# Graph attention with neighbour lists on one core: all half-item records gathered at once, early loads from another queue, and the join of two partial results spread over three steps

## The edit

In the half-item stage the record loads of SP are gone. One indirect DMA gathers the records of all half items to a tile with one item in each partition, DVE copies the two fields out as floats, PE transposes them, and DVE copies the results to tiles that are kept (`rec_k`, `rec_none`); only then the first key/value gather is issued. Every third item POOL copies three index columns to `pick`, from which the gathers take their indices. In each step of that stage POOL now copies the mask words of item i+4 first and gathers item i+5 after that; it was the other way round. At the end of the first stage the early weight loads are issued by POOL, not ACT, and three of the six zeroings no longer wait for `kv_out[1]`. In the last stage the join is split in three (`maxima`, `weigh`, `divide`) over hidden steps 0, 1 and 2, where it had steps 1 and 2, with the wait for the store just before `divide`; the first group's partial results are loaded through three queues, and its join comes ahead of one weight split.

```diff
@@ -287,6 +286,11 @@
             pool.dma_start(*kv_rows(NG - 2)).then_inc(late_out, 16)
             pool.wait_ge(late_out, 16 * 3)
 
+            pool.wait_ge(kv_done, NG * 2 * TG)
+            for dst, src in early:
+                pool.dma_start(dst, src).then_inc(early_in, 16)
+            pool.wait_ge(early_in, 16 * len(early))
+
         @block.tensor
         def _(pe):
             PASSES = ((0, 0), (1, 0), (0, 1))
...
@@ -308,14 +312,14 @@
                 pe.wait_ge(past_done, 1)
                 if n >= 2:
                     pe.wait_ge(tile_read, n - 1)
-                out = l_ps[:, 1 - n % 2, 0:hi - lo]
+                out = l_ps[0:HMAX if kind == "half_rec" else P, 1 - n % 2, 0:hi - lo]
                 ends = past[:, 1 + lo:1 + hi]
                 if kind == "rec":
                     mm = pe.matmul(out, odd_of[:, :], ends, start=True, stop=True)
                 elif kind == "half_tile":
                     mm = pe.matmul(out, ones[0:T - 1, :], half_past[0][0:T - 1, :], start=True, stop=True)
                 elif kind == "half_rec":
-                    mm = pe.matmul(out, size_of[:, :], half_past[1], start=True, stop=True)
+                    mm = pe.matmul(out, half_past[1], end[:, 3:4], start=True, stop=True)
                 else:
                     mm = pe.matmul(out, ones[0:T - 1, :], ends[0:T - 1, :], start=True, stop=kind == "tile")
                     if kind == "reset":
...
@@ -399,9 +403,10 @@
             def items(n):
                 kind, lo, hi = JOBS[n]
                 to, scale = {"tile": (it_tile, float(WORDS)), "reset": (it_reset, -RESET), "rec": (it_rec, float(P)),
-                             "half_tile": (half_tile, float(WORDS)), "half_rec": (half_rec, float(P))}[kind]
+                             "half_tile": (half_tile, float(WORDS)), "half_rec": (half_rec, 1.0)}[kind]
                 act.wait_ge(tile_sum, n + 1)
-                act.activation(to[:, lo:hi], l_ps[:, 1 - n % 2, 0:hi - lo], ACT.Copy, scale=scale).then_inc(tile_read, 1)
+                rows = slice(0, HMAX if kind == "half_rec" else P)
+                act.activation(to[rows, lo:hi], l_ps[rows, 1 - n % 2, 0:hi - lo], ACT.Copy, scale=scale).then_inc(tile_read, 1)
 
             def evicted(n):
 
...
@@ -448,18 +453,18 @@
                 group(g)
             for n in range(len(PAST_READ), len(JOBS)):
                 items(n)
-            for dst, src in early:
-                act.dma_start(dst, src).then_inc(early_in, 16)
+
+            act.wait_ge(counted, 1)
+            act.wait_ge(zeros_set, 1)
+            act.wait_ge(late_out, 16 * 3)
             for b in range(2):
                 act.wait_ge(q_out[b], stored(b))
-                act.wait_ge(kv_out[b], stored(b))
-            act.wait_ge(late_out, 16 * 3)
-            act.wait_ge(counted, 1)
-            act.wait_ge(zeros_set, 1)
-            for buffer in zero:
+            act.wait_ge(kv_out[0], stored(0))
+            for n, buffer in enumerate(zero):
+                if n == len(zero) // 2:
+                    act.wait_ge(kv_out[1], stored(1))
                 act.activation(buffer, zeros[:, :].unsqueeze(2).broadcast_to([P, CK, KVX]), ACT.Copy).then_inc(zero_set, 1)
             act.wait_ge(zero_set, len(zero))
-            act.wait_ge(early_in, 16 * len(early))
 
         @block.vector
         def _(dve):
...
@@ -723,7 +727,15 @@
         ident_b = sb("ident_b", [P, P], BF16)
         which = sb("which", [P, QT], I32)
         R2, R3 = 2, 3
-        rec = ring("rec", NB, [P, CK * REC], I32)
+        rec = [] if alone else ring("rec", NB, [P, CK * REC], I32)
+        if alone:
+
+            rows = sb("rows", [HMAX, P, REC], I32)
+            rows_f = sb("rows_f", [HMAX, REC, P])
+            rec_k = sb("rec_k", [P, HMAX], I32)
+            rec_none = sb("rec_none", [P, HMAX])
+            PICK = NB // 2
+            pick = sb("pick", [P, NB], I32)
         qT = ring("qT", R3, [P, HP, QT])
         words = ring("words", R3, [P, CK, WORDS], I32)
         hits = sb("hits", [P, CK, QT], I32)
...
@@ -828,20 +843,23 @@
                 load_q(it.ahead(Q_AHEAD))
                 if it.reused(1) and it.b % SET == 0:
                     store(Item(it.k - 1 if it.b == 0 else it.k, NB - 1 if it.b == 0 else it.b - 1))
-                load_rec(it.ahead(REC_AHEAD))
+                if not alone:
+                    load_rec(it.ahead(REC_AHEAD))
                 if isinstance(it.i, int) and it.i < len(spread):
                     dst, src = spread[it.i]
                     sp.dma_start(dst, src).then_inc(spread_in, 16)
 
             for b in range(NB):
-                load_rec(Item(0, b))
+                if not alone:
+                    load_rec(Item(0, b))
                 if b == 1:
                     sp.dma_start(ident[:, :], ident_in).then_inc(const_in, 16)
                     sp.dma_start(which[:, :], which_in).then_inc(const_in, 16)
                 if b < Q_AHEAD:
                     load_q(Item(0, b))
-            for b in range(NB, REC_AHEAD):
-                load_rec(Item(0, b))
+            if not alone:
+                for b in range(NB, REC_AHEAD):
+                    load_rec(Item(0, b))
             each_step(sp, step, count)
             last = sp.value_load(count_of[1], min_val=1, max_val=most - 1)
             store(Item(last, NB - 1))
...
@@ -864,11 +882,16 @@
 
             def load_kv(it):
 
-                wait_alone(pool, passed, (rec_in[it.b], it.uses))
+                if not alone:
+                    wait_alone(pool, passed, (rec_in[it.b], it.uses))
+                elif it.b % PICK == 0:
+                    pool.tensor_copy(pick[:, it.b:it.b + PICK], rec_k[:, bass.ds(it.i, PICK)]).then_inc(pick_done, 1)
+                    wait_alone(pool, passed, (pick_done, it.k * (NB // PICK) + (it.b // PICK + 1)))
                 if it.reused(NB):
                     wait_alone(pool, passed, (pv_done, (it.i - NB + 1) * U))
+                index = lambda c: pick[:, it.b:it.b + 1] if alone else rec[it.b][:, c * REC + REC_K:c * REC + REC_K + 1]
                 for c in range(CK):
-                    gather(kv[it.b][:, c, :].bitcast(I32), kv_tab.bitcast(I32), rec[it.b][:, c * REC + REC_K:c * REC + REC_K + 1],
+                    gather(kv[it.b][:, c, :].bitcast(I32), kv_tab.bitcast(I32), index(c),
                            bounds_check=N - 1, oob_is_err=False).then_inc(kv_in[it.b], 16)
 
             def take_words(it):
...
@@ -880,10 +903,18 @@
                 pool.tensor_copy(words[it.b % R3][:, :, :], kv[it.b][:, 0:CK, bass.ds(KVW + tile, WORDS)].bitcast(I32)).then_inc(words_done, 1)
 
             def step(it):
-                load_kv(it.ahead(KV_AHEAD))
-                take_words(it.ahead(WORDS_AHEAD))
+                if alone:
+                    take_words(it.ahead(WORDS_AHEAD))
+                    load_kv(it.ahead(KV_AHEAD))
+                else:
+                    load_kv(it.ahead(KV_AHEAD))
+                    take_words(it.ahead(WORDS_AHEAD))
 
             assert WORDS_AHEAD == KV_AHEAD - 1
+            if alone:
+                gather(rows[:, :, :].rearrange("n p r -> n (p r)"), rec_tab.rearrange("(n p) r -> n (p r)", p=P), it_rec[0:HMAX, 0:1],
+                       bounds_check=BLOCKS * CHUNKS - 1, oob_is_err=False).then_inc(rows_in, 16)
+                pool.wait_ge(recs_done, 2)
             for b in range(KV_AHEAD):
                 load_kv(Item(0, b))
                 if b >= 2:
...
@@ -968,6 +999,11 @@
                 scores(it.ahead(2))
                 values(it)
 
+            if alone:
+                pe.wait_ge(rows_done, REC)
+                for n in range(REC):
+                    pe.transpose(tr_ps[:, n * P:n * P + HMAX], rows_f[:, n, :], ident[0:HMAX, 0:HMAX]).then_inc(rows_turned, 1)
+                pe.wait_ge(recs_done, REC)
             for b in range(3):
                 for u in range(TU):
                     keysT(Item(0, b), u)
...
@@ -1049,12 +1085,15 @@
                                       words[it.b % R3][:, c, :].unsqueeze(1).unsqueeze(3).broadcast_to([P, 8, WORDS, 4]),
                                       which[:, :].rearrange("p (i w n) -> p i w n", w=WORDS, n=4), ALU.bitwise_and).then_inc(chain, 1)
                 dve.wait_ge(chain, at + CK)
-                dve.wait_ge(rec_in[it.b], it.uses)
+                if not alone:
+                    dve.wait_ge(rec_in[it.b], it.uses)
                 if it.reused(R2):
                     dve.wait_ge(s_done, it.i - R2 + 1)
+                none = lambda c: rec_none[:, bass.ds(it.i, 1)] if alone else \
+                    rec[it.b][:, c * REC + REC_NONE:c * REC + REC_NONE + 1].bitcast(F32)
                 for c in range(CK):
                     dve.tensor_scalar(maskT[it.b % R2][:, c, :, :], hits[:, c, :].unsqueeze(1).broadcast_to([P, 2, QT]),
-                                      0.0, rec[it.b][:, c * REC + REC_NONE:c * REC + REC_NONE + 1].bitcast(F32),
```

(78 more changed lines are left out.)

## The computation

```python
mask = adj.astype(jnp.float32) + jnp.eye(n, dtype=jnp.float32)
q = (h @ Wq.T + bq).reshape(n, N_HEADS, D_K)
k = (h @ Wk.T + bk).reshape(n, N_HEADS, D_K)
v = (h @ Wv.T + bv).reshape(n, N_HEADS, D_K)
scores = jnp.einsum('nhd,mhd->hnm', q, k) / jnp.sqrt(jnp.float32(D_K))
scores = jnp.where(mask[None, :, :] == 0, jnp.float32(-1000000000.0), scores)
attn = jax.nn.softmax(scores, axis=-1)
ctx = jnp.einsum('hnm,mhd->nhd', attn, v).reshape(n, D_MODEL)
attn_out = ctx @ Wo.T + bo
h1 = _layer_norm(h + attn_out, ln1_g, ln1_b)
ff = jax.nn.relu(h1 @ W1.T + b1) @ W2.T + b2
h2 = _layer_norm(h1 + ff, ln2_g, ln2_b)
```

## Baseline

| | us |
|---|---|
| median of 3 runs | 2020.84 (2014.95 to 2022.04) |
| profiled execution, its own time | 2020.06 |
| its span | 2018.4 |
| PE matmul busy | 1834.0 (91%) |
| DVE / ACT / POOL busy | 1310.0 / 945.0 / 439.0 |

### One profiled run, no edit

How to read it: one execution, slowest core, us unless ns; L and a number is a source line. 1 busy time by engine, 2 the same in 40 slices (tenths; PEclk the granted TensorE clock), 3 DMA queues, 4 the chain that set the end, 5 groups by cost and what they waited for, 6 DMA issues and landing times. The chain is left out here.

```text
span 2018.4 us, 52549 instructions
## 1 busy us (share of the span) xinstructions
PE 1834.0 (91%) x16528; PEld 1522.7 (75%) x16528; DVE 1310.0 (65%) x3367; ACT 945.0 (47%) x2141; POOL 439.0 (22%) x559
## 2 busy tenths in 40 slices
PE   5999994599999999997876499999999999999997
PEld 4777773477777787775665388888888888888886
DVE  6998866367777777775555665555555666555553
ACT  3222223367777788775665343333333333333331
POOL 0244340334444454444333000000000000000000
PEclk9999997699999999998899699999999999999999
DMA  9999937799899888993565211111111111111100
GB/s 366 389 398 397 368 119 280 257 302 309 290 316 304 288 278 291 304 306 118 162 203 157 66 33 43 40 36 42 37 37 35 39 42 42 42 42 42 32 10 21
DMA packets 178528, 347.40 MB, mean 172 GB/s; under 512 B 49078, under 2 KB 114886, under 8 KB 169760
## 3 DMA queue, kind: packets, MB, share of 16 engines
q0 software_dynamic: 46560, 153.11, 23.3%
q1 hardware_dynamic: 114304, 157.55, 22.9%
q10 hardware_dynamic: 17600, 35.96, 4.9%
HBM read 314.94 MB, written 60.31 MB: 186 GB/s over the span
## 5 line engine op out<-in xcount | busy, mean ns | idle before, releaser
L1303 PE MATMUL ff_hid_ps<-ff_hT,ff_high 128*128 128x256 f32 x2048 | 375.0, 283 | 1.7 <-DVE ff_hT L1491 1.7
L862 POOL DMA_INDIRECT kv<-kv_tab,att_rec x297 | 300.4, 1012 | 306.3 <-issue 122.1
L1303 PEld LDWEIGHTS ff_hid_ps<-ff_hT,ff_high 128*128 128x128 f32 x2048 | 322.4, 189 | 9.2 <-DVE ff_hT L1491 2.1
L1319 PE MATMUL ff_w_ps<-ff_high,ff_hid 128*128 128x512 f32 x1024 | 322.9, 396 | 0.0
L1384 ACT ACTIVATE it_tile<-ff_hid_ps,ff_b 128x256 f32<-128x256 f32 x256 | 107.6, 472 | 437.2 <-PE ff_hid_ps L1303 437.2
L1303 PE MATMUL ff_hid_ps<-ff_hT,rest_w1T 128*128 128x256 f32 x1024 | 290.2, 283 | 0.0
L987 ACT ACTIVATE att_kT<-att_tr_ps 128x512 f32<-128x512 f32 x291 | 176.3, 606 | 220.5 <-PE att_tr_ps L910 220.4
L910 PE MATMUL att_tr_ps<-att_ident,kv 128*128 128x128 f32 x1164 | 194.8, 291 | 79.3 <-DMA kv<-kv_tab,att_rec 62.9
L1539 DVE TENSOR_TENSOR ff_hid<-it_tile,ff_hid 128x512 fp32r<-128x512 f32 x128 | 88.4, 690 | 256.7 <-ACT ff_hid L1387 253.6
L1065 DVE TENSOR_REDUCE att_gmax<-att_s_ps 128x4 f32<-128x1024 f32 (+1 forms) x166 | 179.9, 1083 | 101.4 <-PE att_s_ps L932 70.5
L1001 ACT ACTIVATE att_s<-att_s_ps,att_negm 128x256 f32<-128x256 f32 (+1 forms) x656 | 241.8, 475 | 0.0
(11 more groups left out here) (257 smaller groups left out, 2657.3 us busy)
## 6 DMA issues: line engine op xcount, KB each, us to landing
qkv_adj<-in_adj_tab SPq DMA_DIRECT2D x64, 1024.0 KB, 9.8
att_qT<-q_tab SPq DMA_DIRECT2D x168, 128.0 KB, 2.7
ctx_items<-att_left SPq DMA_DIRECT2D x120, 132.0 KB
kv_tab<-qkv_kv ACTq DMA_DIRECT2D x6, 2056.0 KB, 24.8
qkv_x<-in_xT ACTq DMA_DIRECT2D x8, 1024.0 KB, 14.5
it_reset<-in_x SPq DMA_DIRECT2D x16, 512.0 KB, 3.4
it_rec<-ctx_items SPq DMA_DIRECT2D x62, 132.0 KB, 2.7
ff_half<-ctx_items SPq DMA_DIRECT2D x62, 132.0 KB, 2.7
```

The lines of the kernel that those rows point to most:

```text
L862: return pool.indirect_dma_start(out=out, out_offset=None, in_=src, in_offset=bass.IndirectOffsetOnAxis(ap=index.bitcast(U32), axis=0), ** ...
L1303: mm = pe.matmul(hid_ps[:, n % 2, j * RF:(j + 1) * RF], part(1, k)[:, i, f * P:(f + 1) * P], hT[l][:, i, :], start=(i, l, k) == todo[0], s ...
L1319: mm = pe.matmul(w2_ps[:, t, :], hid[l][:, n % RING, j * RF + t * P:j * RF + (t + 1) * P], part(2, k)[:, n * FB + j, :], start=start, stop ...
```

## Measured

New time over old: 1.0438, so slower.

The changed kernel took 2108.58 us (median; 2106.59 to 2108.84), the kernel before 2020.89 us: ratio 1.0438, 95% interval 1.0417 to 1.0459. In the profiled executions the span grew from 2018.4 to 2107.2 us, by 88.8 us.

A forecast was written before the change was run, and what follows sets the result against it. The prediction took the half-item stage to decide, with its gathers going one at a time. Its terms summed as 2020.8 + 67 + 4 - 11 - 4 - 2 = 2075 us, range 2030 to 2110 us.

The forecast's parts named there:

- The cost of a serial gather: Half-item stage: each gather issued only after the one before landed; an item 4.7 us against 3.1, 67 us more over 42.
- Its reason for the middle: Half-item stage: removing record loads, which compete for the DMA engines, should keep an item at 4.7 us within 4.1 to 5.3.
- The other terms: Outside the serial gathers: +4 us for gathering records first, -11 steady join, -4 first join, -2 earlier zeroing.
- The 2006 us named for the gains alone: Half-item stage: gathers land within 2.5 us of issue, serial order fits 3.1 us an item; chance of faster 0.12.
- All records gathered first: Before the first key/value gather: gathering, transposing and copying all records should cost another 4 us.
- The join over three steps: Steady feed-forward: weights worked out ahead of the store's end remove nearly all PE waits for the join, 11 us less.
- The first join: Start of the last stage: with three load queues and one split moved, it comes about 4 us earlier.
- The earlier zeroing: Zeroing at the end of the first stage, done earlier: worth about 2 us.

## Looking back

### Why the prediction was right in direction, and where its sum missed

The prediction was 2075 us, 2030 to 2110; measured were 2108.6 us, inside the range by 1.4 us. The main cause is as predicted: in the half-item stage GpSimd copies item i+4's mask words, which waits for that item's gather to land, before it issues the gather of item i+5, so gathers of key and value rows go one at a time. With the old order put back in the changed kernel, all else kept, the time went from 2108.6 to 2006.5 us; with the new order alone put into the kernel before, one run took 96.6 us more than that kernel's median. The profiled spans differ by 101.7 us in the one case and by 101.9 us in the other. Copying the words of item i+3 instead, still ahead of the gather, took 2006.6 us, so it is the number of gathers under way that counts, not which call comes first.

**The cost of a serial gather was too small by nearly 1 us; this is the step that missed.** The prediction gave a half item 4.1 to 5.3 us and took 4.7; 35 gathers of the changed kernel stand 5.68 us apart. Its reason for the middle was that without the record loads a gather would land sooner. It hardly does: the median from issue to landing is 4.4 us in the changed kernel and 4.5 us with the new order alone, where the records are still loaded. Nor is the landing mostly a matter of load: the DMA engines were busy only 0.34 of the time here, and with the old order put back, two gathers under way and the engines busy 0.64, the median was 4.8 us. From a gather's issue to the start of the copy that waits for it are 4.6 us on average; the copy takes 0.2 us, and the gap to the next issue is 0.7 us, or 1.1 us each third time, when the index columns are copied, where 0.4 was estimated. From the first gather to the last store the stage took 90.1 us more, and 6.7 us more from there to the next stage: 96.8 us, not 67.

**That the time still fell into the range is in part luck.** Counted as the prediction counts, 42 items at 5.68 instead of 3.1 us are 108 us more, and its sum would be 2116 us, above the range; even its highest cost, 5.3 us, gives only 2100 us. But 3.1 us was read from one stretch of 20 us; over the stage the gathers of the kernel before stand 3.33 us apart, which took part of the miss back: 42 times the difference of 2.35 us is 99 us, near the 96.8 us measured. The other terms come to 13 us less, and with the old order put back the span is 12.9 us shorter than before (2005.5 against 2018.4), though the terms were not each right, as the paragraphs below show. The 2006 us named for the gains alone is not what these terms give, which is 2007.8 us.

The Trainium skill ("DMA: Bandwidth & Descriptors", section "Anatomy of one DMA — SWDGE (gpsimd) path") states a fixed part of about 2.0 us beside bytes over 436 GB/s for a DMA issued by GpSimd. At 106 GB/s and 3.4 items in 20 us an item moves about 0.62 MB, of which 0.26 MB are its queries and its result, so a gather brings about 0.36 MB. The estimate by the Trainium skill's figures is then 2.8 us. The trace has a median of 4.4 us from issue to landing, 3.4 us of it after the issuing instruction ends: longer than the estimate either way, and the measurement decides. The trace agrees that the larger part is not the bytes: at the 419 GB/s that the DMA engines moved from 345 to 350 us, 0.36 MB is an estimated 0.9 us.

**The end of the stage was overlooked.** GpSimd gathers five items ahead, past the end of the list, and the stage ends when those gathers are in: from the issue of the last one to the first DVE instruction of the next stage are 9.0 us in the kernel before, 9.1 us in the changed kernel and 9.0 us with the old order put back. One at a time, the last was issued at 1203.39 us, after the last store at 1200.92 us, and the way from the last store to the next stage grew from 4.9 to 11.6 us: 6.7 us that no term of the sum had. With the old order put back it was 6.2 us.

**All records gathered first: +4 us, as predicted.** From the last full item's store to the first key/value gather it took 10.6 us, where it was 6.75 us. What this gives back was no term of the sum: with the old order put back, the time from the first gather to the last store was 148.4 us, where the kernel before took 154.6 us.

**The join over three steps: -11 us, as predicted.** PE's 11.0 us of waits for the join in the steady groups are gone, as is DVE's wait for the store in the middle of the join (7.8 us); from the first hidden-layer matmul to the end the kernel takes 856.3 us where it took 867.1. With only the last stage changed, the kernel before went to a ratio of 0.9938 (0.9917 to 0.9959).

**The first join: 4 us were predicted, 1.3 came.** The loads over three queues did cease to be the last to come: DVE's first join instruction no longer waits for one. But ScalarE now issues two of these loads before its first weight split, which starts 2.8 us after DVE's first instruction of the stage, where it started at the same time before. DVE's own splits, which wait for it, end later by as much, and stand ahead of the join.

**The earlier zeroing: 2 us were predicted, none came.** ScalarE's last zeroing ends at 342.2 us, 8.5 us earlier than before, but the next stage starts at 355.0 us, where it was 354.2. The DMA engines are busy throughout, at 419 GB/s, from 345 to 350 us, when no engine computes. So the early weight loads probably set that end; no run shows it.

**The lower TensorE clock was no cause.** The granted clock fell from 1.00 to 0.76 of 2.4 GHz on average in the stretch from 1040 to 1060 us, after PE had begun to wait for every gather, and its transposes ran at either level, 0.65 or 1.11 us for four. But among the waits of GpSimd from 985 to 1185 us there is none for PE, and with the order put back the clock was 1.00 again in the same stretch.

What stays open: keeping the records, or the earlier weight loads and zeroing, may be worth a little. With the old order put back the changed kernel took 2006.5 us, the kernel before with the last stage alone changed 2011.2 us. The runs of the two do not overlap, but they come within 0.3 us of each other (2007.13 and 2007.39), and from DVE's first instruction to the last store the half-item stage of the two traces differs by only 1.9 us.

### What to carry to other kernels

When an engine that issues transfers also waits for their landings, write down for each wait which transfer it is, and count how many are under way at that moment: a wait for the one just issued makes the time of each step issue + landing + copy + the gap, here 1.0 + 3.6 + 0.2 + 0.7 to 1.1 us, however idle the DMA engines are. Where PE and the DMA engines are both far from full, as at 13.2 of 20 us and 0.34 here, look for such a chain. The Trainium skill ("Perfetto Trace Analysis", section "Roofline") calls a kernel latency-bound where matmul and HBM utilization are both low. This stage agrees: matmuls fell from 272 to 144 in 20 us and the DMA share from 0.66 to 0.34 together. Take a serial landing from the trace at its full measured length, and add the transfers issued ahead that the stage must still wait for at its end.

### What the hardware showed that was not expected

With one gather under way and the DMA engines busy about a third of the time, the median gather of the half-item stage took 4.4 us from issue to landing without record loads (3.2 to 5.0) and 4.5 us with them (3.4 to 5.8). Taking these competing small transfers away hardly shortened it. With two gathers under way and the engines busy 0.64 to 0.66 of the time, it was 4.8 us without record loads, and with them 5.1 us in the kernel before and 5.4 us in the run with only the last stage changed.
